# One transformer block on one core: q and k stacks loaded in six transfers, setup work moved

## The diff under test

- `split_dram` is laid out by part, dimension and head, so that one stack row (8 heads by 512 positions) is contiguous in HBM. The columns of Wq and Wk are turned by ScalarE after loading, so that the projections come out in the order (dimension, head).
- The two stacks of a unit come in six transfers (three each, of 3, 2 and 1 parts) instead of twelve; their rows go to every second partition. The parts of q and k lie in opposite order.
- The modulation columns for `h_cols` are formed by direct products with the weights as the stationary operand, instead of rows that are copied and transposed.
- The step that stores and broadcasts the modulation rows is later in the list; the first expert's weights and the null rows go out behind the stacks of unit 3 instead of unit 1 and an early step.
- Memsets move: those of the stacks' rows of ones from VectorE to GpSimd, the others within GpSimd. The statistics of the first norm are issued without a wait after each.

```diff
-Q_PART = (0, 0, 0, 1, 1, 2)
-K_PART = (0, 1, 2, 0, 1, 0)
+PART_AT = ((0, 1, 2), (2, 1, 0))
+RUNS = ((3, (0, 0), slice(0, KS, 2)), (2, (0, 1), slice(1, 64, 2)), (1, (0, 2), slice(65, KS, 2)))
...
-    "mods_out": (None, None, (0.939, 1.497), None),
+    "mods_out": (None, None, (1.3, 1.3), None),
...
-        split_dram = nc.dram_tensor("split_dram", [UNITS, 2, P, 3, T], BF16)
+        split_dram = nc.dram_tensor("split_dram", [UNITS, 2, 3, HD, HU, T], BF16)
...
-                    sp.dma_start(split_dram[u, w], parts[w]).then_inc(parts_stored[w], 16)
+                    sp.dma_start(split_dram[u, w].rearrange("a d h t -> (d h) a t"),
+                                 parts[w]).then_inc(parts_stored[w], 16)
...
-                            for g in range(NTERMS):
-                                part = (Q_PART, K_PART)[v][g]
-                                src = split_dram[u, v, :, part, :].rearrange("(h d) t -> d h t", d=HD)
-                                sp.dma_start(stack[g * HD:(g + 1) * HD, :, :], src).then_inc(stack_loaded[u % STACKS], 16)
-                    if early < EARLY and u == 1 and w == 1:
+                            for n, first, rows in RUNS:
+                                src = split_dram[u, v, first[v]:first[v] + n]
+                                sp.dma_start(stack[rows, :, :],
+                                             src.rearrange("a d h t -> (a d) h t")).then_inc(stack_loaded[u % STACKS], 16)
+                    if early < EARLY and u == 3 and w == 1:
                         load_weights(early, first_w_loaded)
                         early += 1
+                        sp.wait_ge(pool_const, NULL_MADE)
+                        sp.dma_start(routed_dram[NULL_ROW:NULL_ROW + P, :], null_rows[:, :]).then_inc(null_stored, 16)
+                        sp.dma_start(sum_dram[N:N + P, :], null_rows[:, 0:D]).then_inc(x1_stored, 16)
...
+            pool.memset(k_stack[0][96:128, :, :].bitcast(F32), TWO_ONES).then_inc(ones_made, 1)
+            pool.wait_ge(ones_made, 1)
...
+            act.wait_ge(qk_loaded, 32)
+            for n in range(2):
+                act.activation(wqk_sb[:, n].rearrange("p j (a d h) -> p (j a) d h", a=2, d=HD),
+                               wqk_rows[:, n].rearrange("p j (a h d) -> p (j a) d h", a=2, d=HD),
+                               ACT.Copy).then_inc(qk_turned, 1)
...
-            modulation(0)
-
-            pe.wait_ge(setup_dve, 3)
+            pe.wait_ge(wmod_loaded[0], 16)
             for m in range(4):
-                ins = pe.transpose(misc2[0][:, m * B:(m + 1) * B], mod_rows[:, m * P:(m + 1) * P], ident[0:B, 0:B])
+                for j in range(DK):
+                    ins = pe.matmul(mx[0][:, m * B:(m + 1) * B], wmod_sb[:, j, m * P:(m + 1) * P], c_silu[:, j, :],
+                                    start=(m == 0 and j == 0), stop=(m == 3 and j == DK - 1), skip_group_check=True)
...
-                elif kind == "ones":
-
-                    dve.memset(k_stack[key[1]][96:128, :, :].bitcast(F32), TWO_ONES).then_inc(ones_made, 1)
```

More of the change, by code:

```diff
@@ L85 @@
     "value_sum": ((0.214, 0.232), (0.175, 0.098)),
-    "constants": (None, None, None, (-0.539, 0.064)),
-    "ones": (None, None, None, (0.164, 1.16)),
+    "constants": (None, None, None, (-0.5, -0.5)),
     "modulation": (None, None, (-0.038, 0.48), None),
-    "mods_out": (None, None, (0.939, 1.497), None),
+    "mods_out": (None, None, (1.3, 1.3), None),
     "route_1": ((-0.72, -0.7), (-0.69, -0.4), (-0.38, -0.35), (-0.3, -0.1), (-0.1, 0.1)),
@@ L169, in attention_steps @@
             spread(s, "constants", [("constants", 1)])
-            spread(s, "ones", [("ones", n) for n in range(STACKS)])
         if s == -2:
@@ L230, in sem @@
             return ctx.enter_context(nc.semaphore(name))
-        split_dram = nc.dram_tensor("split_dram", [UNITS, 2, P, 3, T], BF16)
+        split_dram = nc.dram_tensor("split_dram", [UNITS, 2, 3, HD, HU, T], BF16)
         max_dram = nc.dram_tensor("max_dram", [UNITS, HU, 3, T], BF16)
-        mod_dram = nc.dram_tensor("mod_dram", [B, 5 * D], F32)
+        mod_dram = nc.dram_tensor("mod_dram", [B, 3 * D], F32)
         gb_dram = nc.dram_tensor("gb_dram", [B, D], F32)
@@ L277, in build @@
         wmod_sb = probs_all[:, 0:DK * 6 * D].rearrange("p (j n) -> p j n", j=DK)
+        wqk_rows = z_all[0][:, 0:2 * DK * D].rearrange("p (w j n) -> p w j n", w=2, j=DK)
         mod_rows = probs_all[0:B, DK * 6 * D:DK * 6 * D + 6 * D]
@@ L363, in build @@
         attn_w_loaded = sem("attn_w_loaded")
+        qk_loaded = sem("qk_loaded")
+        qk_turned = sem("qk_turned")
         first_w_loaded = sem("first_w_loaded")
@@ L431, in build @@
         STEPS = attention_steps()
-        IDENT_MADE, CAUSAL_MADE, V0_MADE, NULL_MADE, V1_MADE, CONSTS = 2, 4, 5, 6, 7, 15
+        IDENT_MADE, CAUSAL_MADE, V0_MADE, NULL_MADE, CONSTS = 2, 4, 5, 6, 15
         ON_ACT = ("h_cols", "values", "z_cols", "h2_cols", "router")
@@ L477, in _ @@
             for n, w in enumerate((wq, wk)):
-                sp.dma_start(wqk_sb[:, n], w.rearrange("(j p) n -> p j n", p=P)).then_inc(attn_w_loaded, 16)
+                sp.dma_start(wqk_rows[:, n], w.rearrange("(j p) n -> p j n", p=P)).then_inc(qk_loaded, 16)
             sp.dma_start(wv_sb, wv.rearrange("(j p) n -> p j n", p=P)).then_inc(attn_w_loaded, 16)
@@ L516, in _ @@
             for key in STEPS:
[L517 to L520, removed]
                 if key[0] == "weights":
@@ L540, in _ @@
                     sp.wait_ge(mod_ready, 1)
-                    sp.dma_start(mod_dram[:, :], mod_rows[:, 0:5 * D]).then_inc(mod_stored, 16)
+                    sp.dma_start(mod_dram[:, :], mod_rows[:, 2 * D:5 * D]).then_inc(mod_stored, 16)
                     sp.dma_start(gb_dram[:, :], mod_rows[:, 5 * D:6 * D]).then_inc(gb_stored, 16)
@@ L545, in _ @@
                         sp.dma_start(half.rearrange("p b m d -> p b (m d)"),
-                                     mod_dram[2 * n:2 * n + 2, 2 * D:5 * D].partition_broadcast(P)).then_inc(mods_loaded, 16)
+                                     mod_dram[2 * n:2 * n + 2, :].partition_broadcast(P)).then_inc(mods_loaded, 16)
                 if key[0] == "split":
@@ L633, in _ @@
             made(CAUSAL_MADE)
+            own(pool.memset(v_rows[0], 0.0))
+            const(pool.memset(v_rows[0][:, :, :, HD:HD + 1], 1.0))
+            made(V0_MADE)
+            pool.memset(k_stack[0][96:128, :, :].bitcast(F32), TWO_ONES).then_inc(ones_made, 1)
+            pool.wait_ge(ones_made, 1)
             def early_constants():
-                own(pool.memset(v_rows[0], 0.0))
-                const(pool.memset(v_rows[0][:, :, :, HD:HD + 1], 1.0))
-                made(V0_MADE)
+                pool.wait_ge(xn_ready, TT)
                 own(pool.memset(null_rows[:, :], 0.0))
@@ L642, in early_constants @@
                 made(NULL_MADE)
[L644 to L647, removed]
                 own(pool.memset(earlier[:, :], 1.0))
@@ L661, in late_constants @@
                 const(pool.memset(before[:, 0, :], 0.0))
+            def late_constants():
+                pool.wait_ge(low_ready, 2)
+                for i in range(1, STACKS):
+                    pool.memset(k_stack[i][96:128, :, :].bitcast(F32), TWO_ONES).then_inc(ones_made, 1)
+                    pool.wait_ge(ones_made, i + 1)
+                own(pool.memset(v_rows[1], 0.0))
+                const(pool.memset(v_rows[1][:, :, :, HD:HD + 1], 1.0))
                 made(CONSTS)
@@ L692, in _ @@
                     b = key[1]
-                    pool.wait_ge(stats_ready, b + 1)
+                    pool.wait_ge(stats_ready, 2 * TT * (b + 1))
                     own(pool.tensor_scalar(rstd[:, :], moments[:, :, 1], EPS, None, ALU.add))
@@ L699, in _ @@
                     pool.wait_ge(mid_ready, n + 1)
-                    pool.tensor_tensor(parts[w][:, 2, :], rest[w], parts[w][:, 1, :], ALU.subtract).then_inc(low_ready, 1)
+                    pool.tensor_tensor(parts[w][:, PART_AT[w][2], :], rest[w], parts[w][:, PART_AT[w][1], :], ALU.subtract).then_inc(low_ready, 1)
                 elif kind == "constants":
@@ L712, in _ @@
                         pool.wait_ge(mods_loaded, 32)
-                        pool.wait_ge(attn_w_loaded, 80)
+                        pool.wait_ge(attn_w_loaded, 48)
                     else:
@@ L765, in _ @@
                     _, b, j = key
-                    act.wait_ge(setup_dve, 4)
+                    act.wait_ge(setup_dve, 2)
                     wait_filled(act, key)
@@ L772, in _ @@
                     _, b, i = key
-                    act.wait_ge(pool_const, V1_MADE if b else V0_MADE)
+                    act.wait_ge(pool_const, CONSTS if b else V0_MADE)
                     wait_filled(act, key)
@@ L781, in _ @@
                         act.wait_ge(parts_stored[w], 16 * u)
-                    act.activation(parts[w][:, 0, :], misc[:, :], ACT.Copy,
```

(30 more changed lines are left out.)

## The computation

```python
mod = (silu(c) @ wmod).reshape(4, 6, 1, 256)
sa, ca, ga, sb, cb, gb = (mod[:, i] for i in range(6))     # ga, gb: kept at least 0.25 from zero
h = layernorm(x) * (1 + ca) + sa
q, k, v = (heads(h @ W.T) for W in (Wq, Wk, Wv))
att = softmax(q @ k^T / 4 + causal_mask)
x = x + ga * ((att @ v) @ Wo.T)
h = layernorm(x) * (1 + cb) + sb
x = x + gb * sum over the top 2 of 8 experts of  p_e * (silu(h @ w1[e]) * (h @ w3[e])) @ w2[e]
```

## Where the time went without the edit

| | before |
|---|---|
| time, median of 3 runs | 559.5 us (558.39 to 560.04) |
| profiled execution: its own time | 556.5 us |
| its span in the trace | 554.7 us |
| TensorE matmul busy | 488.7 us, 88% of the span |
| VectorE busy | 286.7 us, 52% |
| ScalarE busy | 253.2 us, 46% |
| GpSimd busy | 212.5 us, 38% |
| chain that ended last: transfers between `split_dram` and the stacks, both ways | 6% + 3% |
| chain that ended last: SyncE issuing the stack loads (L563) | 3% |

### One profiled run, no edit

How to read it: one execution, slowest core, us unless ns; L and a number is a source line. 1 busy time by engine, 2 the same in 40 slices (tenths; PEclk the granted TensorE clock), 3 DMA queues, 4 the chain that set the end, 5 groups by cost and what they waited for, 6 DMA issues and landing times.

```text
span 554.7 us, 10086 instructions
## 1 busy us (share of the span) xinstructions
PE 488.7 (88%) x3514; PEld 352.9 (64%) x3514; DVE 286.7 (52%) x701; ACT 253.2 (46%) x413; POOL 212.5 (38%) x235
## 2 busy tenths in 40 slices
PE   3959697999899898989986899699999999999991
PEld 1432353456464464535542789589999999999981
DVE  4458664875678856777744444852222222323230
ACT  1330153775367554665676256334444444444420
POOL 3420010221342156516426473465444445255522
PEclk9785597999999999989999899989999999999996
DMA  8399645632819056575975333544434343654321
GB/s 288 111 162 218 156 107 65 137 44 76 96 62 152 5 131 118 111 107 194 340 258 207 92 78 59 144 97 86 77 68 77 68 76 68 187 88 84 65 38 19
DMA packets 48194, 64.00 MB, mean 115 GB/s; under 512 B 5380, under 2 KB 38348, under 8 KB 48112
## 3 DMA queue, kind: packets, MB, share of 16 engines
q1 hardware_dynamic: 39120, 48.88, 36.6%
q0 software_dynamic: 9024, 14.47, 14.7%
HBM read 44.05 MB, written 21.39 MB: 118 GB/s over the span
## 4 chain that ended last, share of the span: by engine, by line
PE 62%; DMA 12%; DVE 9%; issue 8%; SPq 3%; POOL 3%; ACT 2%; POOLq 0%; ACTq 0%; DVEq 0%
PE mx L895 25%; PE st L905 11%; DMA arena<-split_dram 6%; PE pv L1010 5%; PE mx L966 4%; PE st L993 3%; SPq L563 3%; DMA split_dram<-arena 3%; PE misc L945 2%; PE mx L970 2%; PE misc L1032 2%; DVE row_max L1291 2%; PE st L887 2%; PE misc L1044 1%; PE st L997 1%
## 5 line engine op out<-in xcount | busy, mean ns | idle before, releaser
L895 PE MATMUL mx<-arena 128*128 128x128 f32 x1248 | 155.3, 279 | 6.2 <-DVE arena L1197 6.2
L895 PEld LDWEIGHTS mx<-arena 128*128 128x128 f32 x1248 | 151.1, 195 | 9.0 <-DVE arena L1197 7.3
L1291 DVE TENSOR_REDUCE row_max<-mx 128x1 f32<-128x512 f32 (+3 forms) x176 | 108.8, 638 | 45.2 <-PE mx L970 43.5
L811 ACT ACTIVATE arena<-st 128x512 f32<-128x512 f32 (+1 forms) x176 | 92.7, 555 | 58.8 <-PE st L997 56.3
L844 ACT ACTIVATE arena<-arena 128x2048 f32 x37 | 70.7, 1911 | 52.3 <-PE mx L895 52.3
L966 PE MATMUL mx<-arena 96*128 96x128 bf16 (+3 forms) x256 | 70.1, 332 | 22.4 <-DMA arena<-split_dram 18.2
L1203 DVE TENSOR_TENSOR arena<-arena,mx 128x512 f32<-128x512 f32 x39 | 26.8, 688 | 113.3 <-PE mx L895 113.3
L905 PE MATMUL st<-arena 128*128 x312 | 74.1, 380 | 1.6 <-DVE arena L1219 0.9
L966 PEld LDWEIGHTS mx<-arena 96*128 96x128 bf16 x256 | 22.8, 104 | 64.4 <-DVE row_max L1291 27.2
L993 PE MATMUL st<-arena 99*128 99x512 bf16 (+3 forms) x256 | 63.2, 306 | 0.5 <-ACT arena L811 0.3
L684 POOL DMA_INDIRECT sum_dram<-arena x25 | 39.7, 1590 | 62.1 <-DVE arena L1219 58.0
(11 more groups left out here) (188 smaller groups left out, 529.7 us busy)
## 6 DMA issues: line engine op xcount, KB each, us to landing
arena<-split_dram SPq DMA_DIRECT2D x96, 128.0 KB, 5.9
arena<-w SPq DMA_DIRECT2D x24, 512.0 KB, 9.1
split_dram<-arena SPq DMA_DIRECT2D x16, 384.0 KB, 2.3
arena<-routed_dram SPq DMA_DIRECT2D x39, 129.5 KB, 2.1
arena<-x SPq DMA_DIRECT2D x3, 512.0 KB, 8.2
arena<-wmod SPq DMA_DIRECT2D x3, 512.0 KB, 6.4
sum_dram<-arena SPq DMA_DIRECT2D x3, 512.0 KB, 8.3
routed_dram<-null_rows SPq DMA_DIRECT2D x9, 129.5 KB, 2.7
```

Source lines behind the costliest of these rows:

```text
L811: act.activation(probs[k][:, h0:h0 + nh, :], src, ACT.Exp).then_inc(exp_done, 1)
L895: ins = pe.matmul(bank[:, i * P:(i + 1) * P], up_w[k % 2][:, which, j, i * P:(i + 1) * P], xg_cols[:, j, :], start=(i == 0 and j == 0), st ...
L1291: dve.tensor_reduce(row_max[:, u % 2, i, h0:h0 + nh], mx[f % 2][:, 0:nh * w].rearrange("p (h s) -> p h s", h=nh), AX_X, ALU.max).then_inc( ...
```

## Timing with the edit

Faster: a run takes 4.2% less time than it did.

The changed kernel takes 537.6 us (median of 4 runs, 532.95 to 538.18); the kernel before, in runs beside it, 559.77 us. The ratio is 0.9584 with a 95% interval of 0.9524 to 0.9644. The profiled execution took 537.2 us, its span is 535.5 us.

A forecast was written before the change was run, and what follows sets the result against it. It took TensorE, busy 88% of the span, to be held by waits for q and k stacks where the change acts. Savings of 7, 3.50, 0.5 and 6 us made 17, less 2: 559.5 − 15 = 544.5 us, range 536 to 554.

The forecast's parts named there:

- TensorE waits for the stacks, and the change takes these waits away: Where the change acts TensorE waits for q and k stacks: 5.51 us, then 3.50; from 60 us on 12.7 in all.
- Six transfers instead of twelve take 2.8 us of issue off every unit: Stack loads of each unit: halving the number of transfers saves about 2.8 us of issue time.
- Long rows and partitions apart: 3 us less per unit: Stack loads: the same bytes move as long rows to partitions apart, estimated 3 us less per unit.
- 5.5 us a unit: Saving per unit on stack loads, said to cover most of the 9.2 us of later waits: 6 us.
- Direct products: 1.2 us ahead of the first projections: Before the first projections: two copies, four transposes and one copy dropped, about 1.2 us.
- Some 11 us by the start of unit 1's first pass: Kernel start to unit 1's first pass: first stack 7 us, second wait 3.50 us, memsets 0.5 us.
- 7 for the first stack: Unit 0's stack arrives 7 us earlier: 2.8 issue, 3 transfer, 1.2 direct products.
- 3.5 for the second wait: Unit 1's stack goes out without modulation rows ahead, lands during unit 0's maxima (some 16 us); its 3.50 us wait goes.
- 0.5 for the memsets: Near the first maxima, memsets leave VectorE: 0.5 us.
- Of the 9.2 us of later waits 6 us go, and 2 us are taken back: Three later units' stack waits of 9.2 us shrink by 6 us; 2 us deducted for VectorE's reductions and colliding loads.
- The amount taken back for collisions: Part of the 2 us deducted: modulation rows and weights now meet later loads; the other reason was VectorE's reductions.
- The strongest way to slower: Store in 1 KB pieces and six loads take longer, stacks 2 us later, modulation store delays maxima: about 565 us; slower 0.06.

## Afterwards

### Why the prediction was right in direction and short in size

The prediction was 15 us less than before (544.5 us); measured were 22.2 us less (559.8 to 537.6), near the lower end of its range of 536 to 554. The main cause is that the rows of each stack transfer go to every second partition, so that they lie over a range of partitions twice as wide. With the old scheme of transfers put back and everything else of the change kept, the kernel took 557.3 us; the rest of the change is thus worth 2 to 3 us. Crossing the two things that the change did to the loads, all with twelve transfers per unit:

| | 16 neighbouring partitions | 16 rows on every second partition |
|---|---|---|
| 1 KB pieces | 557.3 us, 128 KB lands in 5.8 us | 536.65 us, 2.9 us |
| 8 KB rows | 552.5 us, 6.0 us | 537.2 us, 2.8 us |

The spread is worth 15 to 21 us in either row (14 to 21 us by the ratios to the kernel before, timed beside each run). The length of the pieces is worth nothing that can be measured once the rows are apart, and at most 5 us otherwise; there the intervals overlap, and the two runs also differ in issue time, 598 and 420 ns, which was not taken apart.

The Trainium skill, page "SBUF — State Buffer", section "Door 1: The DMA port swizzle", says that "DMA bandwidth depends on how many of the 16 SBUF ports your partitions reach". By the tables of that section in the Trainium skill, 16 neighbouring partitions reach 4 ports and 16 on every second partition of 32 reach 8. The trace agrees: a DMA engine took 117 ns per packet in the one case and 59 ns in the other, on average over a unit's loads and stores.

Point by point:

- *TensorE waits for the stacks, and the change takes these waits away.* Right. They fell from 18.2 us in five stretches to 1.6 us in two; with the old scheme of transfers put back into the changed kernel they were 18.5 us.
- *Six transfers instead of twelve take 2.8 us of issue off every unit.* Mis-sized, and not a cause. The issues of unit 0 shrank from 5.54 to 3.76 us, because each now takes 592 ns (431 before); with twelve transfers of the same rows the kernel took 537.2 us.
- *Long rows and partitions apart: 3 us less per unit.* Together with the issues the prediction counted 5.5 us a unit (its terms add up to 5.8). From the first issue until the engines fall quiet, a later unit took 12.4 us before (136.5 to 148.9) and takes 7.7 us now (121.4 to 129.1), 4.7 us less: about the size, but the prediction named two causes as one. Only the spread counts.
- *Direct products: 1.2 us ahead of the first projections.* These begin 2.9 us earlier (16.25 to 13.32 us), of which 2.3 us are left at the first store of q's parts (24.32 to 21.99; between 21.47 and 22.89 in the runs with the same front). The copies and transposes that the direct products replace kept TensorE for 1.4 us after VectorE's norm rows were done (11.93 to 13.32 us); now it goes on after 0.15 us (10.21 to 10.36). That is the 1.2 us. Most of the rest is a term that the prediction left out: before, the first norm-row instruction of VectorE ran beside a GpSimd memset and took 1.88 us; now that memset runs earlier, and all four such instructions take 1.38 us. This is read from the lines (before, then changed); no run tested the memset alone.

```profile
8.95 1.79 POOL L636 MEMSET arena<- 128x2048 f32 x1
9.02 1.88 DVE L1266 TENSOR_SCALAR arena<-arena,moments,rstd 128x256 f32<-128x256 f32 x1 [1.57 <-POOL rstd L695]
```

```profile
2.81 1.80 POOL L639 MEMSET arena<- 128x2048 f32 x1
8.83 1.38 DVE L1281 TENSOR_SCALAR arena<-arena,moments,rstd 128x256 f32<-128x256 f32 x4 [1.57 <-POOL rstd L705]
```

- *Some 11 us by the start of unit 1's first pass* (7 for the first stack, 3.5 for the second wait, 0.5 for the memsets). The sum was right, 10.6 us (61.60 to 50.99), partly by luck. The first stack was there 5.6 us earlier, not 7: its loads are issued 2.1 us earlier, and from their first issue to the first product it is 3.5 us less (13.4 to 9.9), not 5.8. The other 5.0 us are the 3.5 us of unit 1's wait and 1.5 us by which unit 0's first pass became shorter. The memsets were not the reason: VectorE's two ran at 34.36 and 57.43 us, outside the reductions of that pass. And unit 1's wait alone is no gain: with the old transfers put back in the new order unit 1 waited for nothing either, but later units waited 12.7 us, as much as the kernel before from 60 us on.
- *Of the 9.2 us of later waits 6 us go, and 2 us are taken back.* This is the step that was short: 4 us forecast, 8.6 us measured in the spans (their difference of 19.2 us less the 10.6). Of the waits after 60 us, 0.9 of 12.7 us is left, so 8.3 of the 9.2 went, not 6; the forecast's own 5.5 us per unit was more than the longest of these waits (4.0 us). The amount taken back for collisions did not show: with the old order of modulation rows, null rows and first weights put back the kernel took 536.0 us, so the two orders cost the same as far as can be measured. VectorE's reductions did take something back, as forecast: TensorE's waits for them grew from 3.5 to 5.0 us.
- *A term that was missing: TensorE's clock.* After 5.51 us of waiting for unit 0's stack, TensorE ran that unit's first pass at the lower of its two levels; after 0.78 us it began it at the higher one (the same first product with the mask took 0.63 us and 0.38 us) and was at the lower one by 39.05 us, with only short waits for VectorE in between. The stretches of that pass, the kernel before and then the changed kernel (start:end, length, busy us of PE, PEld, DVE, ACT and POOL with counts, granted clock, share of the DMA engines, GB/s):

```profile
40.10:58.10 18.00, 15.94 (x58) 4.58 (x58) 14.45 (x23) 0.00 (x0) 0.00 (x0) 0.50 0.92 199
```

```profile
34.49:50.99 16.50, 13.63 (x58) 4.01 (x59) 13.49 (x22) 0.69 (x2) 1.15 (x1) 0.64 0.70 196
```

The granted clock is 0.50 in the one and 0.64 in the other, and the same 58 matmul records take some 2 us less of TensorE. The wait for the stack does not settle the level: with 1 KB pieces on every second partition the wait was 0.70 us, yet the pass began at the lower level, and from its first product to the transposes of its maxima took 17.0 us, as in the runs with waits of 1.9 to 5.8 us. Where the wait was 0.78 us (the changed kernel), 0.20 us (the old order put back) and 0.85 us (twelve transfers of 8 KB rows on every second partition), it was 15.1 to 15.7 us. What decides it stays open.

The spans of the two profiled executions, 554.7 and 535.5 us, differ by 19.2 us, and all of it lies ahead of the last 249.7 us, in which both kernels do the same work. In that first part TensorE was busy 4.5 us less (260.6 to 256.1) at a granted clock of 0.95 instead of 0.91, and idle 14.7 us less: together the 19.2 us. Of the idle time, 16.6 us less are waits for stacks, and 1.5 us more are waits for VectorE's reductions. The medians differ by 3 us more than the spans, because the profiled execution of the kernel before (556.5 us) was below its median (559.8) while that of the changed kernel (537.2) was at its own.

- *The strongest way to slower, that the store in 1 KB pieces and fewer, longer loads take longer.* Only the store did, and little: 384 KB lands in 2.6 us instead of 2.3.

### What to carry to other kernels

Before cutting the number of transfers, look at which partitions each one writes: if a load fills few neighbouring partitions, a row order that puts its rows on every second partition can halve the engine time of the same packets, and a contraction over partitions does not care in which order the rows stand as long as both operands agree. Judge such a load by landing time and by the engine time per packet, not by issue time, since the longer issue of twelve transfers that land in 2.8 us cost nothing that could be measured here. And look at all later waits, not only at the one in front of the change: without faster transfers, a wait taken from one unit came back in the next ones. A removed wait of TensorE can also change the granted clock of the work behind it, but here that did not follow the length of the wait from run to run, so it should not be counted on.

### What the runs showed of the hardware that was not expected

- The same 2016 packets of a unit, loads and stores together, took on average 113 and 117 ns of a DMA engine each with 16 neighbouring partitions per load, and 59 ns with 16 rows on every second partition.
- One issue on SyncE's queue took 420 ns (8 KB rows, neighbouring partitions) or 431 ns (1 KB pieces in the layout of the kernel before), but 589 to 592 ns for 8 KB rows on every second partition, and 598 ns for 1 KB pieces gathered from the new order of dimension and head, on neighbouring partitions and apart. What of the access pattern costs these 170 ns was not taken apart.
- Six transfers a unit, of 48, 32 and 16 neighbouring rows (541.9 us), were much better than twelve of 16 neighbouring rows (552.5 us), with the same 8 KB rows.
- A VectorE instruction over 128 by 256 f32 took 1.88 us beside a GpSimd memset of 1.79 us that had begun 0.07 us earlier, and about 0.4 us without one. In the changed kernel the moved memset ran from 2.81 to 4.61 us, and there a VectorE instruction over 128 by 8 took 1.51 us instead of 0.17 (3.13 to 4.64 us).
